# Layers 0 and 2 of a fused Flamingo kernel: attention rewritten around 32-row score products, softmax sums taken beside the values, and expert routing moved into the attention loop

## Chip, cores and metric

One core of one Trainium2 chip. The metric is device time of the whole kernel in microseconds (us), the median of several runs.

## What is computed

The input is 32 sequences of 64 tokens with 256 features (2048 tokens), and a context of 64 tokens with 128 features for each sequence. Eight parts run one after the other, each reading and updating `x`: four cross-attentions (x) and four mixtures of experts (f), called l0x, l0f, l1x, l1f, l2x, l2f, l3x, l3f. All is float32. The parts that the change rewrites:

```
l0x:  16 heads of 16; q = LN_head(ln(x) Wq + bq) * qn_w + qn_b
      keys 0..47 of a sequence: k = LN_head(c Wk' + b), v = c Wv' + b, one softmax over them
      keys 48..63: own weights Wkv_dca and own norms, a second softmax; the two results are added
      x += tanh(g) * (attention @ Wo + bo)
l2x:  32 heads of 8; q and k rotated by position (rope); one softmax over 64 keys
      x += tanh(g) * (softmax(q k / sqrt(8)) v @ Wout + bout)
l0f, l1f, l2f:  logits = ln(x) @ router; the best 2 of 8 experts; x += tanh(g) * sum of w_e * expert_e(ln(x))
```

## The kernel before

Tokens are 16 tiles of 128 (two sequences each), `x` stays in SBUF. Every part is one or more blocks in which each engine has its own hand-written instruction list and waits on semaphores; a barrier stands between blocks.

**Attention of layers 0 and 2** is `narrow_attention` (line 1830 on). For each tile it normalises x (bn_stats L200, bn_aggr L202 on VectorE, the power on GpSimd L220 and L223, apply L209), turns x and the context (L232, L235), projects q and k (L1900, L1903 bias, L1906, L1909 bias) and v (L1919). In layer 0, `centre_qk` subtracts each head's mean (L2141 to L2147), ScalarE squares (L2033), VectorE sums squares (L2153), GpSimd raises 128x32 values to -0.5 (L2109), VectorE scales (L2160). In layer 2 `rotate_qk` does the rope (L2172 to L2180). After turning q and k (L1925), `spread_keys` (L1876, half on VectorE and half on GpSimd) writes for every head a copy of the keys in which all rows but that head's are zero, so that one product with 128 rows gives the scores of eight heads, 512 columns (L1936). Then for each group of eight heads: maximum (L2186), subtraction (L2189), exponentials (L2054), sums (L2196 or L2208), reciprocal, in layer 0 the division (L2201), turning (L1950), copy (L2058), product with values (L1962), division in layer 2 (L2220), turning (L1974), projection (L1982) and the sum into x (L2228). The output bias is added to x by GpSimd (L2122). Each engine's order is one list per tile (`tile(i)`); layer 0 has 2 groups of heads, layer 2 has 4.

**Routing.** Of layers 0 and 2 it is a block of its own after the attention, `route_part` (L422 on): layernorm of all x, logits, two best experts, ranks, and 32 indirect scatters of the rows to DRAM (L517), after which `list_blocks` (L726 on) makes the list of 39 blocks of rows. Its SyncE list begins with `load_next`, the weights of the next attention. Layer 1 routes inside its attention loop instead (`normed_attention` with `routing`): each engine's order is written for a step n, in which jobs of several tiles stand interleaved; scatters are L697.

**Experts.** `expert_part`: SyncE loads each block of rows (L768), TensorE turns it (L790) and runs gate and up (L800), down (L819); GpSimd stores the result (L778). In layer 1 ScalarE's list begins with `load_next`. The next attention draws rows back by indirect DMA (L914) and adds them (L923).

**Setup.** DMAs of x, weights and gates, masks; ScalarE starts a DMA that clears 17.28 MB of row scratch in DRAM, and SyncE clears a second scratch in ten pieces during l0x (L1031). Rope factors are made before l2x.

Of the kernel before, what the change touches and what calls it, by code (L numbers as in the profile page):

```python
# [13 lines left out]
U32 = mybir.dt.uint32  # L14
# [6 lines left out]
P = 128  # L21
# [10 lines left out]
DRAWN = 4  # L32
XR = 4
# [38 lines left out]
def flamingo_kernel(nc, io, out, parts):  # L72
    ctx = ExitStack()
    with ctx:
# [40 lines left out]
        block_no = sb("block_no", [1, NB])  # L115
        scratch = [nc.dram_tensor(f"expert_rows_{n}", (SCRATCH_BLOCKS * P, DIM), F32, kind="Internal").ap() for n in range(2)]
# [123 lines left out]
        v_bias = attn_w[:, 4608:5120].rearrange("p (n d) -> p n d", n=2)  # L240
        out_bias = attn_w[:, 5120:5376]
# [11 lines left out]
        def load_l0x_vectors(sp):  # L253
            k, hd = "l0x", 16
            load(sp, k, row_bias[:, :], io["L0_xattn_bq"].unsqueeze(0))
            load(sp, k, out_bias, io["L0_xattn_bo"].unsqueeze(0).broadcast_to([P, DIM]))
            for half, name in enumerate(("L0_xattn_bk", "L0_xattn_bv")):
                src = io[name].rearrange("(h t d) -> t h d", t=2, d=hd)
                load(sp, k, k_bias[0:1, half * P:(half + 1) * P].rearrange("p (h d) -> p h d", d=hd), src[0:1])
                load(sp, k, v_bias[:, 0, half * P:(half + 1) * P].rearrange("p (h d) -> p h d", d=hd),  # L260
                     src[1:2].broadcast_to([P, P // hd, hd]))
            load(sp, k, k_bias[1:2, :], io["L0_xattn_bkv_dca"][0:DIM].unsqueeze(0))
            load(sp, k, v_bias[:, 1, :], io["L0_xattn_bkv_dca"][DIM:2 * DIM].unsqueeze(0).broadcast_to([P, DIM]))
# [3 lines left out]

        with nc.Block() as block:
# [44 lines left out]
            @block.scalar  # L314
            def _(act):
                if parts[0] == "l0x":
# [5 lines left out]
                    .then_inc(scratch_cleared, 16)  # L322

            @block.vector
            def _(dve):
# [3 lines left out]
                dve.tensor_scalar(quarter_g[:, :], tanh_g[:, 4:8], 0.25, None, ALU.mult).then_inc(gates_scaled, 1)  # L329

# [80 lines left out]
        def route_signals():  # L411
            S = counted
            return dict(stats=S("ln_stats", GROUP), aggr=S("ln_aggr", GROUP), var=S("ln_var", 1), rstd=S("ln_rstd", 1),
                        xn=S("xn_ready", GROUP), turned=S("x_turned", 1), xT=S("xT_ready", KC), logits=S("logits_ready", 1),
                        lg_in=S("logits_copied", 1), g_max=S("gate_max", GROUP), maxima=S("gate_maxima", GROUP),
                        lead=S("lead_taken", 1), lead_t=S("lead_tanh", 1), tops=S("tops_cast", 1), picked=S("experts_picked", 2),
                        chosen=S("experts_chosen", 1), counted_to=S("counts_carried", GROUP), ranked=S("ranks_ready", 1),
                        place=S("place_steps", 2), slots=S("slots_ready", 1), weights=S("gate_weights", 2))

        def route_part(layer, key, nw):  # L420

            wr = router[:, layer, :, :]
            s = route_signals()

            with nc.Block() as block:
                @block.sync
                def _(sp):
                    load_next(sp, key)

                @block.tensor
                def _(pe):
                    pe.wait_ge(weights_in[key], nw)

                    def turn(g):
                        for t in range(GROUP):
                            pe.wait_ge(sem(s["xn"]), at(s["xn"], g, t + 1))
                            if g >= 2 and t == 0:
                                pe.wait_ge(sem(s["xT"]), at(s["xT"], g - 2, KC))
                            for k in range(KC):  # L440
                                mm = pe.transpose((bank_t, bank_p)[g % 2][k][:, t * P:(t + 1) * P],
                                                  xn_all[:, g * GROUP + t, k * P:(k + 1) * P], ident[:, :])
                        mm.then_inc(sem(s["turned"]), 1)

                    def logits(g):
                        pe.wait_ge(sem(s["xT"]), at(s["xT"], g, KC))
                        if g >= 2:
                            pe.wait_ge(sem(s["lg_in"]), at(s["lg_in"], g - 2, 1))
                        for t in range(GROUP):
                            for k in range(KC):  # L450
                                mm = pe.matmul(bank_s[g % 2][:, t * EXPERTS:(t + 1) * EXPERTS],
                                               xT_all[:, g % 2, k, t * P:(t + 1) * P], wr[:, k, :],
                                               start=(k == 0), stop=(k == KC - 1))
                        mm.then_inc(sem(s["logits"]), 1)

                    def rank(g):
                        pe.wait_ge(sem(s["chosen"]), at(s["chosen"], g, 1))
                        if g >= 1:
                            pe.wait_ge(sem(s["place"]), at(s["place"], g - 1, 1))
                        pe.matmul(bank_o[:, 0:GROUP * EXPERTS], earlier[:, :], chose(g), start=True, stop=False)  # L460
                        pe.wait_ge(sem(s["counted_to"]), at(s["counted_to"], g, GROUP - 1))
                        pe.matmul(bank_o[:, 0:GROUP * EXPERTS], ones[:, :],
                                  carried[:, g * GROUP:(g + 1) * GROUP, :].rearrange("p t e -> p (t e)"),
                                  start=False, stop=True).then_inc(sem(s["ranked"]), 1)

                    def total():
                        pe.wait_ge(sem(s["counted_to"]), at(s["counted_to"], GROUPS - 1, GROUP))
                        pe.matmul(bank_y[:, 0:EXPERTS], ones[:, :], carried[:, TILES, :], start=True, stop=True)\
                            .then_inc(totals, 1)

                    turn(0)
                    turn(1)
                    for g in range(GROUPS):
                        logits(g)
                        if g + 2 < GROUPS:
                            turn(g + 2)
                        rank(g)
                    total()

                @block.scalar  # L480
                def _(act):
                    def copy(g):
                        act.wait_ge(sem(s["turned"]), at(s["turned"], g, 1))
                        if g >= 2:
                            act.wait_ge(sem(s["logits"]), at(s["logits"], g - 2, 1))
                        for k in range(KC):
                            act.activation(xT_all[:, g % 2, k, :], (bank_t, bank_p)[g % 2][k][:, :], ACT.Copy)\
                                .then_inc(sem(s["xT"]), 1)

                    def lead(g):  # L490
                        act.wait_ge(sem(s["lead"]), at(s["lead"], g, 1))
                        act.activation(leads_t[:, g, :], leads[:, g, :], ACT.Tanh, scale=0.5).then_inc(sem(s["lead_t"]), 1)

                    copy(0)
                    copy(1)
                    for g in range(GROUPS):
                        lead(g)
                        if g + 2 < GROUPS:
                            copy(g + 2)

                @block.gpsimd
                def _(pool):
                    def rstd(g):
                        pool.wait_ge(sem(s["aggr"]), at(s["aggr"], g, GROUP))
                        pool.tensor_tensor(vars_r[:, g, :], mvs_r[:, g, :, 1], ln_eps[:, :].broadcast_to([P, GROUP]), ALU.add)\
                            .then_inc(sem(s["var"]), 1)
                        pool.wait_ge(sem(s["var"]), at(s["var"], g, 1))
                        pool.tensor_tensor(rstds_r[:, g, :], vars_r[:, g, :], minus_half[:, 0:GROUP], ALU.pow)\
                            .then_inc(sem(s["rstd"]), 1)

                    def scatter(g):
                        pool.wait_ge(sem(s["slots"]), at(s["slots"], g, 1))
                        if g == 0 and layer == 0:
                            pool.wait_ge(scratch_cleared, 16)
# [2182 lines left out]
```

## Time and profile before

| | us |
|---|---|
| median of 3 runs | 2042.24 (2038.84 to 2046.19) |
| the profiled execution's own time | 2039.81 |
| its span | 2038.2 |
| TensorE (PE) busy in the span | 1680.6 (82%) |
| VectorE (DVE) busy | 1237.2 (61%) |
| GpSimd (POOL) busy | 746.9 (37%) |
| ScalarE (ACT) busy | 714.6 (35%) |
| mean granted TensorE clock, of full | 0.886 |

### The profile page before, as it was taken

The numbers are of one execution on the slowest core, as the hardware profiler recorded it, in microseconds if no ns is written. First come the engines' busy times: TensorE is split into PE (matmuls) and PEld (weight loads), VectorE is DVE, ScalarE is ACT, GpSimd is POOL, SyncE is SP. The second block draws the span as 40 slices with busy tenths as digits, with TensorE's granted clock in tenths as the row PEclk, the third lists the DMA queues.
The fourth block names the chain that finished last, engine by engine and source line by source line (L and its number), as shares of the span: only waits on it lengthen the run. The fifth ranks groups of instructions, "written<-read, shape, count | busy, mean of one in ns | idle before, by whom it ended". The sixth has DMA issues, their size and how long they took to land. (4 is left out here: it accounts for less than half of the span.)

```text
span 2038.2 us, 33530 instructions
## 1 busy us (share of the span) xinstructions
PE 1680.6 (82%) x11140; PEld 1195.0 (59%) x11140; DVE 1237.2 (61%) x2964; ACT 714.6 (35%) x2353; POOL 746.9 (37%) x911
## 2 busy tenths in 40 slices
PE   2788876588999999996993787777399799999986
PEld 1455545365666666764551454455266588888875
DVE  1688886244666666653335988997233465665554
ACT  1243331244566555561331343342033222222211
POOL 2566554334555555441113544442511211110000
PEclk9788885798999999997996888887599899999987
DMA  9523104334000000002215000003222110000001
GB/s 360 195 123 130 40 2 168 122 120 121 18 27 27 25 29 30 17 14 72 94 66 160 14 20 19 15 9 109 100 92 73 43 37 23 25 19 14 12 3 42
DMA packets 91580, 134.10 MB, mean 66 GB/s; under 512 B 19563, under 2 KB 77685, under 8 KB 88085
## 3 DMA queue, kind: packets, MB, share of 16 engines
q1 hardware_dynamic: 69888, 72.41, 10.9%
q0 software_dynamic: 14832, 40.52, 6.0%
q10 hardware_dynamic: 6692, 19.03, 2.4%
q8 instruction: 94, 1.54, 0.3%
q14 instruction: 74, 0.60, 0.1%
HBM read 66.51 MB, written 65.40 MB: 65 GB/s over the span
## 5 line engine op out<-in xcount | busy, mean ns | idle before, releaser
L1936 PE MATMUL bank_s<-qk_all,o_all 128*64 128x512 f32 x384 | 143.0, 879 | 70.6 <-DVE E L2189 50.7
L800 PE MATMUL bank_p<-ffn_w,E 128*128 x468 | 174.3, 496 | 0.5 <-issue 0.3
L883 DVE SCALAR_TENSOR_TENSOR E<-E,bank_p 128x128 f32<-128x128 f32 (+2 forms) x117 | 40.8, 349 | 218.9 <-ACT E L849 218.9
L778 POOL DMA_DIRECT2D expert_rows<-qk_all x117 | 63.4, 542 | 275.6 <-DVE qk_all L895 274.3
L1876 POOL TENSOR_TENSOR qk_all<-o_all,head_mask 128x512 f32<-128x512 f32 (+1 forms) x64 | 112.0, 1771 | 130.5 <-ACT o_all L2040 95.9
L1394 POOL TENSOR_TENSOR rnorm<-ssq_e,minus_half 128x4 f32<-128x4 f32 x128 | 134.7, 1052 | 10.1
L220 POOL TENSOR_TENSOR var<-mv,ln_eps 128x1 f32<-128x1 f32 x48 | 14.5, 302 | 328.0 <-DVE mv L202 328.0
L1634 PE MATMUL bank_y<-attn_w,o_all 128*128 128x256 f32 x512 | 118.0, 385 | 10.5 <-DVE o_all L1740 10.5
L1582 PE MATMUL bank_p<-xcT,attn_w 128*128 128x128 f32 x1024 | 123.3, 279 | 1.2 <-ACT xcT L1659 1.2
L1269 PE MATMUL bank_y<-attn_w,o_all 128*128 128x256 f32 x512 | 121.2, 380 | 1.2 <-DVE o_all L1484 1.2
L1582 PEld LDWEIGHTS bank_p<-xcT,attn_w 128*128 128x128 f32 x1024 | 119.8, 194 | 3.6 <-ACT xcT L1659 1.8
L2054 ACT ACTIVATE E<-E 128x512 f32<-128x512 f32 x96 | 60.5, 630 | 172.1 <-DVE E L2189 172.1
L1634 PEld LDWEIGHTS bank_y<-attn_w,o_all 128*128 128x128 f32 x512 | 94.9, 190 | 33.6 <-DVE o_all L1740 21.9
L1936 PEld LDWEIGHTS bank_s<-qk_all,o_all 128*64 128x64 f32 x384 | 31.8, 183 | 138.5 <-issue 115.6
L914 POOL DMA_INDIRECT drawn_rows<-expert_rows,slots_i x96 | 94.1, 980 | 40.8 <-issue 35.9
L1336 ACT ACTIVATE stage<-bank_p 128x128 f32<-128x128 f32 x344 | 90.9, 287 | 46.7 <-PE bank_p L1218 35.7
L790 PE MATMUL bank_t<-ident,PT 128*128 128x128 f32 x234 | 47.0, 284 | 70.0 <-DMA PT<-expert_rows 70.0
L800 PEld LDWEIGHTS bank_p<-ffn_w,E 128*128 128x128 f32 x468 | 82.1, 196 | 38.6 <-issue 26.4
L1269 PEld LDWEIGHTS bank_y<-attn_w,o_all 128*128 128x128 f32 x512 | 93.5, 190 | 18.9 <-issue 9.0
L1876 DVE TENSOR_TENSOR qk_all<-o_all,head_mask 128x512 f32<-128x512 f32 (+1 forms) x64 | 99.4, 1592 | 2.9 <-ACT o_all L2048 2.8
L1666 ACT ACTIVATE qk_all<-bank_p 128x512 f32<-128x512 f32 x64 | 38.2, 597 | 173.8 <-PE bank_p L1582 173.8
L790 PEld LDWEIGHTS bank_t<-ident,PT 128*128 128x128 f32 x234 | 33.5, 146 | 105.6 <-DMA PT<-expert_rows 71.5
(380 smaller groups left out, 4217.0 us busy)
## 6 DMA issues: line engine op xcount, KB each, us to landing
expert_rows<-ffn_w ACTq DMA_DIRECT2D x1, 17280.0 KB, 47.1
expert_rows<-ffn_w SPq DMA_DIRECT2D x10, 1728.0 KB, 5.7
PT<-expert_rows SPq DMA_DIRECT2D x117, 128.0 KB, 2.0
expert_rows<-qk_all POOLq DMA_DIRECT2D x117, 128.0 KB, 2.0
c_tok<-in_ctx_dram SPq DMA_DIRECT2D x64, 64.0 KB, 1.9
attn_w<-in_L_xattn_Wq_dram SPq DMA_DIRECT2D x2, 2048.0 KB, 7.8
attn_w<-in_L_xattn_Wo_dram SPq DMA_DIRECT2D x2, 2048.0 KB, 16.2
ffn_w<-in_L_ffn_Wd_dram SPq DMA_DIRECT2D x3, 1024.0 KB, 11.8
```

The costliest lines, as they stand in the source:

```text
L778: pool.dma_start(scratch_blocks[layer % 2][r], rows_out[:, j % RING, :]).then_inc(rows_stored[j % RING], 16)
L790: mm = pe.transpose(bank_t[j % 2][:, k * P:(k + 1) * P], rows_in[:, j % RING, k * P:(k + 1) * P], ident[:, :])
L800: mm = pe.matmul(bank_p[j % 2][:, 0:2 * hid], rowsT[:, j % 2, k, :], wgu[k][:, e, :], start=(k == 0), stop=(k == KC - 1))
L914: pool.indirect_dma_start(drawn_rows[:, i % DRAWN, n, :], None, scratch[(blocks_run[0] - 1) % 2], bass.IndirectOffsetOnAxis(slots_i[:, n, ...
L1269: mm = pe.matmul(bank_y[:, 0:DIM], OT[:, h, :], w2[:, h, :], start=(h == 0), stop=(h == 15))
L1336: ins = act.activation(stage[:, j % 2, h * P:(h + 1) * P], bank[:, h * P:(h + 1) * P], ACT.Square, accum_out=ssq[:, 4 * j + h:4 * j + h + 1])
L1394: pool.tensor_tensor(rnorm[:, c], ssq_e[:, c], minus_half[:, 0:4], ALU.pow).then_inc(sem(rn), 1)
L1582: mm = pe.matmul(bank_p[j % 2][:, h * P:(h + 1) * P], m[:, k, 4 * j + h, :], xcT[:, k, :], start=(k == 0), stop=(k == KC - 1))
L1634: mm = pe.matmul(bank_y[:, 0:DIM], OT[:, 8 * g + h, :], w2[:, 8 * g + h, :], start=(g == 0 and h == 0), stop=(g == 1 and h == 7))
L1876: eng.tensor_tensor(kb[:, f, b, :, :], qkT_n[:, 2 + f, b * SEQ:(b + 1) * SEQ].unsqueeze(1).broadcast_to([P, in_half, SEQ]), head_mask[:, 0 ...
L1936: mm = pe.matmul(bank_s[g % 2][rows, :], qkT_n[:, f, rows], kb[:, f, b, h0:h0 + 8, :], start=True, stop=True)
L2054: act.activation(E[:, g, :, :], E[:, g, :, :], ACT.Exp, scale=score_scale).then_inc(sem(ex), 1)
```

## The change

- `narrow_attention` is rewritten as lists by step n, like layer 1's, with jobs of up to nine tiles interleaved. TILES + 8 steps in layer 0, TILES + 9 in layer 2.
- Scores: a product uses 32 rows, which hold 2 heads (layer 0) or 4 (layer 2). ScalarE writes the keys as 2 or 4 masked copies while it evacuates the turned keys; `spread_keys` goes. In layer 0 a wait stands between the two 32-row quarters of a group of eight heads.
- Sums of exponentials: each pair of heads has two columns of ones (masked by key range) beside its values, so the product with the values gives sums too; the division comes after it, for both softmaxes of layer 0 apart, then their sum.
- Exponentials of group 0 (layer 0) and of groups 0 to 2 (layer 2) are one ScalarE instruction for each head and key range, with the negated maximum as bias, straight from PSUM; the last group keeps the subtraction on VectorE.
- Layer 0's Wq, Wk and their biases are centred once in setup, so `centre_qk` goes. The output bias is a product of one row; layer 0's value bias is folded into it.
- Routing of layers 0 and 2 runs in the loop; `route_part` goes.
- `load_next` stands first on ScalarE in every `expert_part`.
- Rope factors are made in the kernel's setup; `pos` is loaded there first on ScalarE's queue. Context rows of layer 0 come in four DMAs a tile.

```diff
-        def route_part(layer, key, nw):
...
+                if layer == 0 and i == 0:
+                    pool.wait_ge(scratch_cleared, 16)
...
-                    if layer == 1:
-                        load_next(act, key)
+                    if layer == 2:
+                        for r in range(XR):
+                            act.wait_ge(scattered[r], 16 * 2 * (TILES // XR) * (layer + 1))
+                    load_next(act, key)
...
+                    def score(i, g):
+                        pe.wait_ge(sem(qkT), at(qkT, i, 1))
...
+                        for c in range(quarters):
+                            q = quarters * g + c
+                            dims = slice(32 * q, 32 * q + 32)
+                            if c == 1:
+                                pe.wait_ge(sem(scores[g]), at(scores[g], i, 1))
+                            for f in range(2):
+                                place = (2 * c + f) * same * SEQ
+                                for b in range(2):
+                                    rows = slice(b * SEQ, (b + 1) * SEQ)
+                                    mm = pe.matmul(bank[rows, place:place + same * SEQ], qT_n[dims, f, rows],
+                                                   kb[dims, f, :, rows], start=True, stop=True)
+                            mm.then_inc(sem(scores[g]), 1)
...
+                                mm = pe.matmul(pv_bank(i, g)[rows, place * wide:(place + 1) * wide], PT[:, g, a, rows],
+                                               v_sp[:, b, pair, :], start=True, stop=True)
...
+                        pe.matmul(bank_y[:, 0:DIM], ones[0:1, :], out_row, start=True, stop=False)
...
+                    if split:
+                        for n in range(steps):
+                            on(route_turn, n - 5)
+                            on(turn_qk, n - 3)
+                            on(values, n - 4, 0)
+                            on(values, n - 4, 1)
+                            on(route_logits, n - 5)
+                            on(project_v, n - 3)
+                            on(score, n - 3, 0)
+                            on(turn_o, n - 4)
+                            on(turn_x, n - 1)
+                            on(score, n - 3, 1)
+                            on(project_o, n - 4)
+                            on(project_qk, n - 1)
+                            on(route_rank, n - 5)
+                            on(turn_probs, n - 3, 0)
+                            on(turn_probs, n - 3, 1)
...
+                        for h in range(8):
+                            for n, (a, e) in enumerate(segs):
+                                ins = act.activation(E[:, g, h, a:e], bank[:, h * SEQ + a:h * SEQ + e], ACT.Exp,
+                                                     bias=smax[:, g, n, h:h + 1])
...
+                        dve.reciprocal(inverse, part[:, :, 2 * hd:2 * hd + 2]).then_inc(sem(rec[g]), 1)
```

## Rows read from the trace of the kernel before

**Rows 1.** Stages: length, busy PE, PEld, DVE, ACT, POOL, clock, DMA, GB/s.

```profile
18.60:70.00 51.40, 25.20 (x64) 13.98 (x65) 16.81 (x41) 6.88 (x20) 17.39 (x14) 0.80 1.00 391
90.00:280.00 190.00, 159.81 (x964) 100.29 (x963) 159.52 (x352) 74.92 (x187) 115.20 (x80) 0.83 0.19 79
317.40:380.90 63.50, 26.20 (x114) 24.28 (x114) 29.68 (x170) 5.16 (x12) 36.15 (x40) 0.50 0.47 168
472.50:953.60 481.10, 455.25 (x3026) 309.67 (x3026) 298.78 (x752) 265.98 (x1249) 246.99 (x376) 0.97 0.12 34
1160.00:1320.00 160.00, 121.20 (x1039) 75.12 (x1037) 143.68 (x188) 60.24 (x126) 78.62 (x59) 0.86 0.06 18
1407.20:1470.40 63.20, 26.19 (x115) 24.29 (x115) 29.79 (x170) 5.17 (x12) 36.07 (x40) 0.50 0.45 154
```

**Rows 2.** Adds into x, l0x, l2x, l1x: least/mean/most ns, start range.

```profile
L2228 DVE SCALAR_TENSOR_TENSOR x<-bank_y,tanh_g,x x16: 472/476/485, 94.2 to 316.8; 128x256 f32<-128x256 f32 x16
...
L2228 DVE SCALAR_TENSOR_TENSOR x<-bank_y,tanh_g,x x16: 384/479/484, 1148.1 to 1406.7; 128x256 f32<-128x256 f32 x16
...
L1491 DVE SCALAR_TENSOR_TENSOR x<-bank_y,tanh_g,x x16: 483/484/485, 528.0 to 934.1; 128x256 f32<-128x256 f32 x16
```

**Rows 3.** Timeline of PE in stretches of l0x, l1x and l2x: start us, us.

```profile
78.25 1.92 PE L1936 MATMUL bank_s<-qk_all,o_all 128*64 128x512 f32 x8
80.09 0.44 PE L1974 MATMUL bank_t<-ident,o_all 128*128 128x128 f32 x2
...
183.37 0.60 PE L1925 MATMUL bank_t<-ident,qn 128*128 128x128 f32 x4
183.81 1.03 PE L1982 MATMUL bank_y<-attn_w,o_all 128*128 128x256 f32 x4
184.67 1.03 PE L1900 MATMUL bank_p<-attn_w,xcT 128*128 128x256 f32 x4
...
187.94 0.98 PE L1950 MATMUL bank_s<-ident,E 128*128 128x128 f32 x7
...
715.24 1.15 PE L1237 MATMUL bank_s<-qk_all 128*64 128x64 f32 x32
716.32 0.66 PE L1227 MATMUL bank_t<-ident,qn 128*128 128x128 f32 x4
...
1240.34 2.04 PE L1962 MATMUL bank_o<-o_all,PT 128*64 128x16 f32 x64
```

**Rows 4.** Groups by line and form in l0x (three) and l2x (the last).

```profile
L1876 DVE TENSOR_TENSOR qk_all<-o_all,head_mask 128x512 f32<-128x512 f32 x24 | 17.1, 749 | 0.0
...
L2109 POOL TENSOR_TENSOR rnorm<-ssq_e,minus_half 128x32 f32<-128x32 f32 x12 | 65.2, 5437 | 0.9
...
L2025 ACT ACTIVATE o_all<-bank_t 128x32 f32<-128x32 f32 x11 | 2.4, 218 | 0.0
...
L1876 DVE TENSOR_TENSOR qk_all<-o_all,head_mask 128x1024 f32<-128x1024 f32 x18 | 43.9, 2477 | 0.1
```

**Rows 5.** Timeline at the start of l0x, of SP's queue and of PE.

```profile
18.62 9.65 SPq L1012 DMA_DIRECT2D c_tok<-in_ctx_dram  x2
...
28.81 31.77 SPq L160 DMA_DIRECT2D ffn_w<-in_L_ffn_wi_dram  x4
...
69.27 0.37 PE L235 MATMUL bank_t<-ident,c_tok 128*128 128x128 f32 x1 [4.12 <-DMA c_tok<-in_ctx_dram]
```

**Rows 6.** Timeline between attention and experts, layers 0 and 1.

```profile
317.55 0.38 SPq L160 DMA_DIRECT2D attn_w<-in_L_xattn_Wq_dram  x1
...
319.79 11.71 SPq L160 DMA_DIRECT2D gcol<-in_L_xattn_gq_dram  x1
...
380.91 0.69 PE L790 MATMUL bank_t<-ident,PT 128*128 128x128 f32 x2 [28.03 <-DMA PT<-expert_rows]
...
951.37 0.46 ACTq L160 DMA_DIRECT2D pos<-in_fside_BxSx_dram  x1
...
953.62 0.69 PE L790 MATMUL bank_t<-ident,PT 128*128 128x128 f32 x2 [11.96 <-DMA PT<-expert_rows]
```

More of the change, by code:

```diff
@@ L32 @@
 DRAWN = 4
+MAIN = 48
 XR = 4
@@ L605, in routing @@
-        def routing(layer, key, nw, xn_r, xT_r):
+        def routing(layer, key, xn_r, xT_r):
             S = counted
@@ L1029, in tile @@
                     load_next(sp, key)
-                if key == "l0x" and 2 <= i < 12:
-                    sp.dma_start(pieces(scratch[1])[:, i - 2, :], ffn_w[:, 8192:8192 + ZEROS]).then_inc(other_cleared, 16)
             load_context(sp, 0, s, s["turned"])
@@ new lines, in by_chunk @@
+            def by_chunk(name, n=1, first=0, last=chunks):
+                return {g: S(name + ("" if g == 0 else f"_{g}"), n) for g in range(first, last)}
+            scores = by_chunk("scores_ready", quarters)
+            ex, p_turned, pT, pv = (by_chunk(n) for n in (
+                "exp_ready", "probs_turned", "probsT_ready", "pv_ready"))
+            smx, low = by_chunk("score_max", len(segs)), by_chunk("scores_lowered", first=by_head)
+            rec, scaled = by_chunk("sum_inverse", last=2 if split else 1), by_chunk("pv_scaled", last=2 if split else 0)
@@ new lines, in in_order @@
+            def in_order(*places):
+                return [(kind, n - late, *which) for n in range(steps) for late, kind, *which in places
+                        if 0 <= n - late < TILES]
+            if split:
+                steps = TILES + 8
+                turn_at = in_order((5, "route"), (3, "qk"), (3, "v"), (4, "o"), (1, "x"))
+                score_at = in_order((3, "scores", 0), (3, "scores", 1))
+                sum_at = in_order((5, "logits"), (4, "y"), (5, "rank"))
+            else:
+                steps = TILES + 9
+                turn_at = in_order((4, "x"), (6, "v"), (7, "route"), (6, "o"), (4, "qk"))
+                score_at = in_order((5, "scores", 0), (5, "scores", 1), (5, "scores", 2), (5, "scores", 3))
+                sum_at = in_order((7, "y"), (8, "rank"), (7, "logits"))
@@ L1887, in _ @@
+                    rows(0)
+                    rows(1)
+                    load_next(sp, key)
+                    for i in range(2, TILES):
+                        rows(i)
+                        if split and i < 12:
+                            sp.dma_start(pieces(scratch[1])[:, i - 2, :], ffn_w[:, 8192:8192 + ZEROS])\
+                                .then_inc(other_cleared, 16)
                 @block.tensor
                 def _(pe):
-                    def keys_of(part, b=None):
-                        return c_parts[:, part, 0 if b is None else 1 + b, :, :].rearrange("p r t -> p (r t)")
@@ new lines, in sum_parts @@
+                    def sum_parts(i):
+                        for g in range(2):
+                            dve.wait_ge(sem(scaled[g]), at(scaled[g], i, 1))
+                        if i >= 1:
+                            wait_turned(dve, "o", i - 1)
+                        both = o_parts.rearrange("p (q f n c) -> p q f n c", f=2, n=2, c=2 * hd)
+                        dve.tensor_tensor(o_sb.rearrange("p (f q c) -> p q f c", f=2, q=4), both[:, :, :, 0, :], both[:, :, :, 1, :],
+                                          ALU.add).then_inc(sem(o_in), 1)
@@ new lines, in _ @@
+                    for w, mean in rows:
+                        dve.tensor_reduce(mean, w, AX, ALU.add).then_inc(centred, 1)
+                    for n, (w, mean) in enumerate(rows):
+                        dve.wait_ge(centred, n + 1)
+                        dve.scalar_tensor_tensor(w, mean.unsqueeze(2).broadcast_to(list(w.shape)), -1.0 / hd, w, ALU.mult, ALU.add)\
+                            .then_inc(centred, 1)
+                    dve.wait_ge(cols, 4)
+                    dve.tensor_copy(out_row, bank_t[1][0:1, 0:DIM]).then_inc(cols, 1)
@@ L2399, in run_l3f @@
+            w_v = wkv[:, DIM:2 * DIM].rearrange("p (h d) -> p h d", d=hd)
+            narrow_attention(2, "l2x", hd, wq, [wkv[:, 0:DIM]], [[w_v[:, odd::2, :] for odd in range(2)]], wo,
+                             aw(6144, XR, DIM), aw(7168, 2, KC, P))
         def run_l3f():
```

1212 lines of the change are left out of this document (573 added, 639 removed).

## The prediction, made before the changed kernel was run

> **What bounds the kernel now.** I read the page first: TensorE is busy 82% of the span at a mean clock of 0.886, so the question is in which stages it is not the bound. The table by stage answers [rows 1]. In the steady part of l0x VectorE and TensorE are both busy 84% of 190 us, the clock at 0.83; in that of l2x VectorE is busy 90% and TensorE 76%. In l1x, whose lists are interleaved, TensorE is busy 95% at 0.97 and VectorE 62%. In the two routing blocks, 63 us each, no engine is busy over 57% and the clock is 0.50. The adds into x [rows 2] time the loops: l0x from 94.2 to 316.8, some 15.8 us a tile in the middle; l2x from 1148.1 to 1406.7, 19 to 20; l1x 27.9, with shorter last intervals. So in layers 0 and 2 the tile takes what VectorE's list and the hand-overs take, and TensorE fills its gaps.
>
> **TensorE's prices at full clock**, from starts, not durations [rows 3]. Four transpositions: 183.37 to 183.81, 0.11 each. Four records of 256 columns: 183.81 to 184.67, 0.216 each, so a 256-column product (two records) costs 0.43. Eight score records of 512 columns: 78.25 to 80.09, 1.84, half of 8 x 0.43: outputs on the two halves of PSUM's rows run side by side. Twelve records from 184.67 to 187.94, four of them of one or two rows, take 3.27 against 12 x 0.216 = 2.59: 0.34 more for each one-row or two-row product. L1237 has 32 records of 64 columns: 0.93 in pairs, 1.08 measured up to the next, and with the latency before it I take 0.25 for an episode on half the array. 64 value records of 16 columns: 1.95.
>
> **l0x, TensorE per tile after.** Transpositions: x and context 4, q and k 4, probabilities 8, o 2, routed row 2, 20 x 0.11 = 2.2. q and k: 6 products and 2 biases, 2.6 before the 0.34s. Values' projection, 0.86, half of before, since it now runs in pairs. Scores: 16 products of 128 columns, 1.7, as before. Values 0.96, output with its bias row 1.3, logits and ranks 0.8. Sum 10.4. Then the episodes: projection and values 0.25 each, three narrow products 3 x 0.34 = 1.0, and two groups of 32-row products. No row has a product of 32 rows. Bounds for a group: nothing if such a change is free, or below nothing if quarters overlapped (a rival); 1.3 if the halves don't pair (0.86 more) and the wait costs 0.4 besides; I take 0.3 to enter and 0.4 for the wait between quarters, in which the first must end and signal, nearer to the half-array episode of [rows 3]. That is 1.4. Total 13.3. As check, the same prices give 11.1 for the loop of before, where PE is busy 13.3 at 0.83 of the clock [rows 1], 11.0.
>
> **A rule against the change.** On the rows above, entering and leaving a half-array episode costs about 0.25. The Trainium skill, TensorEngine Tiling (Array Packing), Key Properties, says that a change of tiling mode, though not of tile, drains the engine. By it the episodes are a real cost here, 2.9 us in l0x and 2.55 in l2x; without any drain the two loops would be 16 x 5.4 = 87 us shorter on TensorE alone.
>
> **l0x, the others.** VectorE loses the copies of keys (2 x 0.75 [rows 4]), the mean and subtraction, both sums of exponentials, both divisions; it gains two scalings of parts with reciprocals, their sum, and routing: from 13.3 to 9.9. GpSimd keeps the power of 128x32 values, 5.4 [rows 4], loses two key copies of 1.2, and gets 2.6 of routing: 9.9 in all. ScalarE gets 16 exponentials for one group, which are 3.5 by the 218 ns of a small one [rows 4], and four masked key copies: 11.0 by durations, about 8 by starts, since small ones overlap. All are under 13.3. l1x's list sums to 27.3 and takes 27.9 [rows 2], so I add 0.5 for hand-overs: **13.8 a tile**.
>
> **l2x.** TensorE: 27 transpositions 2.9, q and k 1.3, values' projection 0.43, scores 3.4 (32 records of 256 columns in pairs), values 1.95, output 1.3, logits and ranks 0.75: 12.1. Four score episodes at 0.3, values and their projection 0.25 x 4, the bias row 0.34: 2.55. Total 14.6, **15.1 a tile**. VectorE loses 2 x 2.5 of key copies [rows 4], three of four subtractions and the sum of 2.3, and gains routing: 11.6 for some 17. ScalarE: 24 exponentials, 5.8 by durations, 3 by starts; 13.7 or 9.5 in all. GpSimd 6.7.
>
> **Start of l0x.** Setup gets the ropes (their VectorE steps stood in 6 us ahead of l2x) and `pos` in small pieces: 7 to 8 us. Centring, masks and the folded bias: 6 to 7 more, mostly beside the loads. But the third tile's context is behind SP's load of ffn_w (28.81 to 60.58), under the clearing of 17.28 MB, and lands near 69 [rows 5], with the DMA share at 1.00 up to 70 [rows 1]. This stands whatever setup does, so the first add moves little: 94.2 to about 92: the third tile is turned in step 3 of the list and the first add stands in step 4, some 1.7 periods or 23 us on. Twelve intervals of 13.8: 257.6; the last three shorten as in the old loops (13, 9, 9): last add near **289**, for 316.8.
>
> **To the experts.** In l1x, routed in its loop, the first expert transposition comes at 953.6, 19.5 after the last add at 934.1 [rows 2, 6]. `load_next` stands first on ScalarE there, but its issues are short. In layers 0 and 2 one issue takes 11.7 us on SP's queue (319.79 to 331.50, and the set some 14 [rows 6]). On ScalarE the copies of expert rows stand behind it: 14.4 - 2.8 of those that l1x has in its 19.5, 11.5 more. Bounds: nothing, if the long issue stems from SP's queue alone, and 14.4. What was 63 us of routing becomes 31: experts of layer 0 begin at 289 + 31 = 320, not 380.9: **61 us**.
>
> **l2x in time.** The ropes go, but the draws' indirect DMAs on GpSimd still pace the start: main loop 1 us earlier. It begins near 1088 on the scale of before. l1x begins at 472.5 and has its first add at 528.0, two of its periods; here a tile takes four steps, the first of them part empty, so I take 2.8 periods, 43 us: first add 1131 for 1148.1; 13 intervals of 15.1, then 13 and 10: last add 1350. Plus 19.5 and 11.8: 1381.6 for 1470.4, **89 us**. The scatters (32 x 1.0 us) lie in the loop on GpSimd, two a tile; uncovered they would be 2 us a tile. Output bias adds (0.7, 1.7 on GpSimd) were hidden and cost or save nothing. The SP list keeps the clearing in ten pieces; with four context DMAs a tile it issues some 2 us a tile, beside 13.8.
>
> **Sum.** 61 + 89 = 150, from the profiled run's 2039.8: **1890 us**. The median of the runs stood 2.4 above that execution; 1890 stands for both.
>
> **Rivals.**
> *Close engines (0.22).* ScalarE by durations is at 11.0 and 13.7, VectorE and GpSimd at 9.9 of 13.8, and each waits in order: a late copy stalls TensorE, whose clock then falls, as in l0x of before (0.83 with PE busy 84%). For: l2x has ScalarE at 13.7 of 15.1. Against: l1x at 0.97, with ScalarE busy 55%. At 1.2 to 1.9 more a tile, 31 tiles: 45 us, 1935.
> *Cheaper than thought (0.14).* The long issue does not hold ScalarE (-23), or the 32-row episodes cost a third of my price (-25): 1850 to 1867.
> *Row groups side by side (0.03).* Products on different rows of the array would overlap, scores fall to a quarter of their columns: 16 x (1.3 + 2.6) = 62 us, 1828. Against: all products of a quarter use the same 32 rows, a wait stands between the quarters in layer 0, and in layer 2 other work does. The Trainium skill (the same page, Theoretical Speedup) gives up to 4 times for a dimension of 32 or less; here the order of work prevents it.
> *Routing isn't hidden (0.03).* If the scatters or ranks hold the loop, the change does not do what it says: 2 x 25 us back, 1940.
> *Slower (0.03).* The waits within a tile (quarter to quarter, probabilities to values) open gaps such as the routing blocks have, where PE is busy 41% at clock 0.50 [rows 1]. The 31 tiles hold 31 x 14.4 = 446 us at full clock; the gain of 150 is gone when they run at a mean of 0.75 (446/0.75 = 595), 4.8 us more a tile. At 0.70 it would be 2080. Against: l1x of the same form at 0.97.
>
> **Numbers.** The main case has 0.55. Its own range is 1870 to 1910. Down to 1845 lies the cheap case, up to 1945 the close engines and the routing. About 0.3% is what a measurement of this kernel can tell from no change. Slower takes the last rival's 0.03, within 0.3% hardly a case, 0.01; faster 0.96.
>
> **What would show it.** Adds 13.8 apart in l0x and 15.1 in l2x, first near 92, last near 289. Clock 0.95 or more in both loops. No L1876, L2141 rows. VectorE busy some 72% and 77% of the loops. Last add to first expert transposition 31 us, with an 11 to 12 us issue on ScalarE's queue in it. Score episodes 0.3 to 0.7 longer than their columns. l1x, l3x and l3f unchanged within 3 us. The prediction is wrong if a period is over 15.3 or 16.5, if TensorE's idle there is before a wait for ScalarE or GpSimd, or if the first add is past 105.

## The result and the profile after

The changed kernel takes 1990.57 us (median of 4 runs, 1979.95 to 1995.55) against 2040.97: ratio 0.9742, interval 0.9699 to 0.9786. The forecast was 1890, range 1845 to 1945. The direction is right, the gain a third of what was forecast.

The stages of the changed kernel, in the table by stretch, columns as in [rows 1]: l0x in its steady part, l0x to experts, l1x, l2x in its steady part, l2x to experts.

```profile
100.00:300.00 200.00, 198.44 (x1492) 143.02 (x1492) 102.75 (x365) 111.49 (x346) 105.62 (x89) 0.75 0.18 69
326.00:350.00 24.00, 5.97 (x20) 4.35 (x19) 8.25 (x34) 0.60 (x2) 7.72 (x9) 0.50 0.40 146
448.50:907.80 459.30, 449.46 (x3014) 305.44 (x3014) 291.33 (x722) 265.49 (x1247) 241.94 (x370) 0.99 0.11 32
1110.00:1380.00 270.00, 270.00 (x2104) 191.33 (x2102) 141.59 (x417) 156.68 (x540) 66.89 (x96) 0.73 0.08 25
1390.00:1413.00 23.00, 4.29 (x16) 3.58 (x16) 7.63 (x34) 0.60 (x2) 5.75 (x7) 0.50 0.38 139
```

TensorE is busy 99% of l0x and all of l2x, and its granted clock there is 0.75 and 0.73. In l1x, which the change leaves alone, it is busy 98% at 0.99. VectorE is at 51% and 52% of the two loops, ScalarE at 56% and 58%. So the interleaving does what it is built for: no engine makes TensorE wait. And yet the clock is lower than in the loops of before, which had gaps and a clock of 0.83 and 0.86 [rows 1].

The adds into x in l0x and in l2x, answering to [rows 2]:

```profile
L2249 DVE SCALAR_TENSOR_TENSOR x<-bank_y,tanh_g,x x16: 483/484/484, 87.3 to 327.7; 128x256 f32<-128x256 f32 x16
...
L2249 DVE SCALAR_TENSOR_TENSOR x<-bank_y,tanh_g,x x16: 483/484/485, 1109.7 to 1389.7; 128x256 f32<-128x256 f32 x16
```

In l0x they are 15.5 and 18.6 us apart in turn, 17.1 on average; in l2x 17, 20 and 21, on average 19.4. The sum of the gain, stage by stage between the two profiled spans (2038.2 and 1993.9):

| stretch | before | after | difference |
|---|---|---|---|
| start to last add of l0x | 316.8 | 327.7 | +10.9 |
| to the first expert transposition | 64.1 | 22.9 | -41.2 |
| experts, to first add of drawn rows in l1x | 91.7 | 97.9 | +6.2 |
| l1x and its experts, to l2x's first draw | 616.6 | 613.3 | -3.3 |
| l2x to its last add | 317.5 | 327.9 | +10.4 |
| to the first expert transposition | 63.7 | 23.7 | -40.0 |
| experts, to first add of drawn rows in l3x | 153.6 | 163.0 | +9.4 |
| l3x and l3f | 414.2 | 417.5 | +3.3 |

All that was gained is the two routing blocks. Both rewritten loops are slower than before, with the routing now in them: 240.4 us from the first add of l0x to its last for 222.6, and 280.0 for 258.6 in l2x.

This is what TensorE does before the clock falls, in one tile of l0x (timeline, start us, us). The granted clock is 1.00 from 193.2 to 200.0, then 0.50 to 203.4.

```profile
194.04 0.61 PE L517 MATMUL bank_y<-router,PT 128*128 128x8 f32 x4
194.58 1.09 PE L1852 MATMUL bank_t<-attn_w,o_all 128*64 128x128 f32 x16
195.60 1.37 PE L1884 MATMUL bank_s<-qk_all,o_all 32*64 32x128 f32 x16
196.91 0.44 PE L1915 MATMUL bank_t<-ident,o_all 128*128 128x128 f32 x2
197.18 0.38 PE L1823 MATMUL bank_t<-ident,xn 128*128 128x128 f32 x2
197.40 0.38 PE L1825 MATMUL bank_t<-ident,c_even 128*128 128x128 f32 x2
197.71 1.37 PE L1884 MATMUL bank_o<-qk_all,o_all 32*64 32x128 f32 x16
199.02 0.69 PE L1921 MATMUL bank_y<-attn_w,ones 1*128 1x256 f32 x2
199.64 1.75 PE L1923 MATMUL bank_y<-attn_w,o_all 128*128 128x256 f32 x4
```

There is no gap in it. There is a run of work that uses little of the array: 8 columns moved, 64 columns of weights, 32 rows, one row. From the start of its first record to the next record of another kind, a group of scores takes 1.30 at full clock (forecast 0.86 + 0.7, the entry included) and a product of one row 0.62 (forecast 0.43 + 0.34, with what its neighbours lose).

Between attention and experts, ScalarE's queue and TensorE, answering to [rows 6], first of layer 0, then of layer 2:

```profile
344.08 13.07 ACTq L165 DMA_DIRECT2D gcol<-in_L_xattn_gq_dram  x1
357.18 0.57 ACTq L165 DMA_DIRECT2D gcol<-in_L_xattn_gk_dram  x1
...
350.60 0.69 PE L672 MATMUL bank_t<-ident,PT 128*128 128x128 f32 x2 [14.97 <-DMA PT<-expert_rows]
353.46 0.69 PE L672 MATMUL bank_t<-ident,PT 128*128 128x128 f32 x2 [2.17 <-DMA PT<-expert_rows]
358.32 2.07 PE L682 MATMUL bank_p<-ffn_w,E 128*128 x4 [4.16 <-ACT E L724]
...
1406.94 15.37 ACTq L165 DMA_DIRECT2D mask_u<-in_mask_BxS_bf_dram  x2
...
1422.87 3.78 PE L682 MATMUL bank_p<-ffn_w,E 128*128 x4 [7.11 <-ACT E L724]
```

The long issue is no shorter on ScalarE's queue than it was on SyncE's, and the gate product waits for the copy behind it. Why it is long stays open: the issue right behind it, `gcol` from `gk`, has the same 128 pieces of 4 bytes and takes 0.57 us.

### The profile page after: what moved, and what is told of

Its sections match the earlier page's. It is cut to its first block and busy times, and to the rows that moved or that the text cites. A ratio compares the mean times of both kernels' runs of the same rounds, so it can differ in the third digit from the quotient of the medians.

```text
span 1993.9 us, 36468 instructions
## 1 busy us (share of the span) xinstructions
PE 1773.1 (89%) x12158; PEld 1292.8 (65%) x12158; DVE 1008.6 (51%) x2815; ACT 822.7 (41%) x2939; POOL 613.8 (31%) x871
## 5 line engine op out<-in xcount | busy, mean ns | idle before, releaser
L682 PE MATMUL bank_p<-ffn_w,E 128*128 x468 | 176.3, 501 | 11.3 <-ACT E L724 11.3
L490 POOL TENSOR_TENSOR route_s<-route_s,ln_eps 128x1 f32<-128x1 f32 x48 | 10.8, 224 | 288.6 <-DVE route_s L486 288.6
L2048 ACT ACTIVATE E<-bank_s,smax 128x64 f32<-128x64 f32 (+2 forms) x432 | 87.6, 341 | 2.5 <-DVE smax L2201 2.4
L2115 POOL TENSOR_TENSOR rnorm<-ssq_e,minus_half 128x32 f32<-128x32 f32 x16 | 87.1, 5443 | 1.4 <-POOL ssq_e L2111 0.2
L1098 PEld LDWEIGHTS bank_t<-ident,qn 128*128 128x128 f32 x512 | 61.0, 143 | 39.9 <-issue 29.6
L1884 PE MATMUL bank_s<-qk_all,o_all 32*64 32x128 f32 (+1 forms) x696 | 83.2, 366 | 4.0 <-ACT qk_all L2009 1.6
L1321 DVE TENSOR_TENSOR qn<-bank_p,rnorm 128x512 f32<-128x512 f32 x86 | 59.1, 687 | 54.6 <-POOL rnorm L1265 54.6
## 6 DMA issues: line engine op xcount, KB each, us to landing
ffn_w<-in_L_ffn_Wd_dram SPq DMA_DIRECT2D x3, 1024.0 KB, 13.1
```

Of the source, the lines that this page charges most:

```text
L682: mm = pe.matmul(bank_p[j % 2][:, 0:2 * hid], rowsT[:, j % 2, k, :], wgu[k][:, e, :], start=(k == 0), stop=(k == KC - 1))
L1884: mm = pe.matmul(bank[rows, place:place + same * SEQ], qT_n[dims, f, rows], kb[dims, f, :, rows], start=True, stop=True)
L2048: ins = act.activation(E[:, g, h, a:e], bank[:, h * SEQ + a:h * SEQ + e], ACT.Exp, bias=smax[:, g, n, h:h + 1])
L2115: pool.tensor_tensor(rnorm[:, :], ssq_e[:, :], minus_half[:, 0:32], ALU.pow).then_inc(sem(rn), 1)
```

## The experiments

Two theories stood at first. **R**: the clock falls for products of few rows, with 32 rows or one. **N**: it falls for all narrow work alike, also with 64 weight columns or 8 moved columns, and for the waits. In the diffs a minus is the changed kernel, and `...` stands for lines left out.

**e1: scores with 128 rows.** The scores are then sums over four quarters of heads.

```diff
-  mm = pe.matmul(bank[rows, place:place + same * SEQ], qT_n[dims, f, rows],
-                 kb[dims, f, :, rows], start=True, stop=True)
+  mm = pe.matmul(bank[rows, place:place + same * SEQ], qT_n[:, f, rows],
+                 kb[:, f, :, rows], start=True, stop=True)
```

> Each score product of layers 0 and 2 reads all 128 rows of q and of the masked keys instead of 32; number, columns and places of the products and every wait stay. The scores are then sums over four quarters of heads, so what is computed differs. Theory R (the clock falls because 32-row products fill little of the array): granted clock in both loops goes from 0.75 to over 0.9, the period of the adds in l0x from 17.1 to some 14 and in l2x from 19.4 to some 15.5, the kernel about 16 x 3 + 16 x 4 = 110 us shorter, near 1880. Theory N (it falls because a third of the list is work that takes little of TensorE, whatever its rows: 64-column weights, 8-column and one-row products, waits): clock stays within 0.03 of 0.75, the time within 15 us of 1990.

Measured 1860.34 us (ratio to before 0.9119, interval 0.9104 to 0.9134): 130 us under the changed kernel, for the same products at the same places. The steady parts of l0x and l2x of this run, by stretch:

```profile
100.00:260.00 160.00, 156.80 (x1583) 118.38 (x1584) 106.59 (x383) 117.37 (x370) 108.68 (x91) 1.00 0.22 82
1060.00:1240.00 180.00, 180.00 (x1898) 132.52 (x1896) 128.70 (x383) 144.55 (x497) 60.39 (x89) 1.00 0.11 35
```

The clock is 1.00 in both, the adds are 13.0 and 14.25 apart. A score group takes 1.26 to 1.31 us, as at full clock in the changed kernel, so its own price did not change: the tile runs at the other clock. The wait between quarters and the changes between 64 and 128 weight columns are still there, so they don't take the clock by themselves. This also gives the periods at full clock, 13.0 and 14.25, where the prediction had 13.8 and 15.1.

**e2: no one-row and two-row bias products**, so the three biases are missing from what is computed.

```diff
-  pe.matmul(bank[:, 0:DIM], ones[0:1, :], row_bias[0:1, :], start=False, stop=True)
...
-  mm = pe.matmul(bank[:, DIM:2 * DIM], key_side[:, :, :], k_bias, start=False, stop=True)
...
-  pe.matmul(bank_y[:, 0:DIM], ones[0:1, :], out_row, start=True, stop=False)
```

> The products of one and two rows (bias of q, of k, of the output) are left out in layers 0 and 2, so the three biases are missing from what is computed. At full clock they cost 0.62, 0.62 and 0.62 us a tile in l0x and 0.62 in l2x. Theory R: the clock stays, the kernel gains 16 x 2.5 us / 0.75 at most in work, some 40 to 50 us. Theory N: the clock also rises by a few hundredths, gain 60 or more. If neither holds and these products stand where another wait rules, under 20.

Measured 1869.4 us (0.9178, 0.9151 to 0.9206), 121 less than the changed kernel. Theory R had named far too little; theory N had the gain (60 or more), but a rise of the clock by a few hundredths only. In work the 64 products are 64 x (0.43 + 0.33) = 49 us at full clock (the 0.33 is measured in e11). The other 72 is the clock: 0.94 in l0x from 100 to 240 and 0.90 in l2x from 1040 to 1240. Since a one-row product is few-row work too, theory R should have said so. The score products stayed at 32 rows and the clock is 0.94, so in the changed kernel no single kind has taken the clock alone.

**e3: the next weights' loads on SyncE, after eight loads of rows.**

```diff
   for j in range(NB):
+      if j == RING and layer != 1:
+          load_next(sp, key)
       load_rows(j)
...
-  load_next(act, key)
+  if layer == 1:
+      load_next(act, key)
```

> The next weights' loads of layers 0 and 2 are issued by SyncE after its first eight loads of rows instead of standing first on ScalarE. If ScalarE's issue of 13 to 15 us is what holds the first gate products (idle of 4.2 and 7.1 us before them, stretch of the experts 6.2 and 9.4 us longer than before), the kernel is 10 to 16 us shorter. If SyncE's issue then holds row loads instead, the difference is within 5 us, and TensorE idles before a transposition of rows.

Measured 1987.41 us (0.9782, 0.9717 to 0.9848), not told apart from the changed kernel. The trace shows why. In layer 0 the first gate product comes 19.5 us after the last add instead of 30.6, but then:

```profile
353.07 1.12 PE L684 MATMUL bank_p<-ffn_w,E 128*128 x4
367.57 0.69 PE L674 MATMUL bank_t<-ident,PT 128*128 128x128 f32 x2 [13.38 <-DMA PT<-expert_rows]
```

SyncE's issue of 12.47 us keeps the ninth load of rows back, and a block of layer 0's experts takes under 2 us, so eight do not last. From last add to the first draw's add layer 0 takes 124.3 us for 120.8. In layer 2, with wider experts, a block takes 3 us, eight nearly cover the issue (3.38 us of idle where layer 0 has 13.38), and that stretch is 176.7 for 186.7. The two expectations came true, each for one layer; in the whole, the second.

**e4: the disputed kinds of product by themselves**, after the kernel, with dense products of 128 rows (here L2693) between them.

```diff
+  dense(60)
+  for i in range(180):
+      b = i % 2
+      pe.matmul(bank_s[i // 4 % 2][b * SEQ:(b + 1) * SEQ, 0:P], attn_w[0:32, b * SEQ:(b + 1) * SEQ], attn_w[0:32, 1024:1152], start=True, stop=True)
+  dense(80)
+  for i in range(180):
+      b = i % 2
+      pe.matmul(bank_s[i // 4 % 2][b * SEQ:(b + 1) * SEQ, 0:P], attn_w[:, b * SEQ:(b + 1) * SEQ], attn_w[:, 1024:1152], start=True, stop=True)
...
+  for i in range(180):
+      q = i % 4
+      pe.matmul((bank_s[0], bank_p[0], bank_p[1], bank_y)[q][0:64, 0:P], attn_w[32 * q:32 * q + 32, 0:SEQ], attn_w[32 * q:32 * q + 32, 1024:1152], start=True, stop=True)
```

> After the unchanged kernel TensorE alone runs stretches of one kind of product, nothing else to do, 17 to 35 us of dense 128-row products between them: 32 rows by 64 columns of weights, 128 by 64, value-like (128 by 64, 68 columns moved), one row, transpositions, 8 columns moved, and 32-row products that go round the four row groups. Theory R: granted clock 0.5 in the 32-row and one-row stretches, 1.0 in the 128-row ones with 64 weight columns. Theory N: 0.5 also in the stretches with 64 weight columns and with 8 moved columns. If row groups run side by side, the last stretch moves a product in under half the time of the first stretch's; the time of the kernel is some 400 us more, which says nothing.

This kernel ran once. The timeline gives the length of the first six stretches:

```profile
2024.24 35.50 PE L2698 MATMUL bank_s<-attn_w 32*64 32x128 f32 x360
...
2097.08 19.87 PE L2702 MATMUL bank_s<-attn_w 128*64 128x128 f32 x360
...
2151.61 28.62 PE L2706 MATMUL bank_p<-attn_w 128*64 128x68 f32 x960
...
2214.90 30.78 PE L2709 MATMUL bank_o<-attn_w 1*128 1x256 f32 x80
...
2282.13 32.91 PE L2712 MATMUL bank_y<-ident,attn_w 128*128 128x128 f32 x300
...
2349.42 36.17 PE L2715 MATMUL bank_y<-attn_w 128*128 128x8 f32 x180
```

And the table by stretch the granted clock, in this order: 32 rows; 128 rows by 64 weight columns; 68 columns moved; one row; transpositions; 8 columns moved; 32 rows going round the four row groups.

```profile
2024.20:2059.60 35.40, 35.40 (x361) 35.10 (x360) 0.00 (x0) 0.00 (x0) 0.00 (x0) 0.55 0.01 1
...
2097.10:2116.80 19.70, 19.70 (x361) 19.61 (x360) 0.00 (x0) 0.00 (x0) 0.00 (x0) 1.00 0.01 2
...
2151.70:2180.10 28.40, 28.40 (x960) 28.39 (x960) 0.00 (x0) 0.00 (x0) 0.00 (x0) 1.00 0.02 4
...
2214.90:2245.50 30.60, 30.60 (x81) 23.76 (x80) 0.00 (x0) 0.00 (x0) 0.00 (x0) 0.56 0.00 1
...
2282.20:2314.80 32.60, 32.60 (x301) 32.60 (x300) 0.00 (x0) 0.00 (x0) 0.00 (x0) 1.00 0.00 1
...
2349.50:2385.30 35.80, 35.80 (x181) 35.80 (x179) 0.00 (x0) 0.00 (x0) 0.00 (x0) 0.53 0.00 1
...
2422.10:2432.00 9.90, 9.90 (x361) 9.81 (x360) 0.00 (x0) 0.00 (x0) 0.00 (x0) 1.00 0.02 5
```

TensorE is busy all the time in every one of them. Alone, 32-row products, one-row products and products that move 8 columns lose the clock (the 0.55 is 1.00 at the start of the stretch and 0.50 from 2027.6 on); 64 weight columns, 68 moved columns and transpositions keep it. So neither theory holds as it was put: R left out the 8 moved columns, N took in the 64 weight columns. In numbers, a record of 32 rows and one of 128 rows move the same columns, but 360 of them last 35.5 us and 19.9 us. In the last stretch the row groups run side by side: 360 records in 9.8 us, 0.027 each. That is half of the 0.055 of the 128-row stretch, whose records run in pairs, and a quarter of the 0.109 of the transpositions, which move 128 columns one at a time. The clock stays at 1.00, though for a stretch of 9.9 us only.

The Trainium skill, TensorE: Matmul & The Clock Gate, Part 1 (The HAM clock gate), says that the gate is set by how busy TensorE has been. The trace does not agree where products are narrow: busy 100% of 35.4 us at a clock of 0.55; the measurement decides. The same page of the Trainium skill, Part 3 (Packing small matmuls), says that products on different row groups run at once, and this the bench bears out: 0.027 us a record for 0.055.

**e5: biases as products of 128 rows.** A cleared 128-row region gets the bias in row 0 (the two key biases in rows 0 and 1); same result.

```diff
-  pe.matmul(bank_y[:, 0:DIM], ones[0:1, :], out_row, start=True, stop=False)
+  pe.matmul(bank_y[:, 0:DIM], ones[:, :], wide_out, start=True, stop=False)
```

and likewise for the biases of q and k.

> The one-row and two-row bias products of layers 0 and 2 become products of 128 rows whose other rows are zeros: same result, 0.43 us at full clock for 0.62. Theory R (rows in use decide the clock): as without them, clock near 0.9 in both loops for 0.75 and 0.73, and 64 products of 0.43 us more than in the run without biases (1869): near 1895. Theory W (in that run the clock rose because the list got shorter, not because of the rows): the clock stays at 0.75, the gain is 64 x 0.2 / 0.75 = 17 us, near 1973.

Measured 1894.45 us (0.9293, 0.9268 to 0.9318), where 1895 was expected by rows and 1973 by a shorter list alone. So filling rows with zeros gave 96 us. Some 20 of them are the products' own price, which e11 gives at full clock against e1 (1840.24 for 1860.34); the other 76 are the clock. The same list runs at two rates here: five intervals of the adds in l0x are 13.1 to 13.8 us, then seven are 12.1. In two stretches of the loops:

```profile
100.00:240.00 140.00, 138.52 (x1390) 115.65 (x1390) 96.00 (x340) 103.95 (x330) 98.15 (x83) 0.95 0.24 95
1070.00:1250.00 180.00, 180.00 (x1685) 132.41 (x1683) 116.08 (x343) 126.27 (x435) 57.53 (x85) 0.88 0.11 33
```

**e6: in l0x, quarters of both groups in turn**, on other rows of the array and in other banks, with the turning of o and of x between first and second quarters.

```diff
-  on(score, n - 3, 0)
+  on(score_quarters, n - 3, 0)
   on(turn_o, n - 4)
   on(turn_x, n - 1)
-  on(score, n - 3, 1)
+  on(score_quarters, n - 3, 1)
```

> In l0x only, the first quarters of both groups of heads are issued in turn (other rows of the array, another bank), then the turning of o and x, then both second quarters, where the changed kernel does a whole group at a time with a wait between its quarters. Columns and results stay. By the stretch of the bench in which row groups take turns (0.027 us a record for 0.055 in pairs), score episodes of l0x fall from 2 x 1.30 to some 2 x 0.65 us a tile, and the wait between quarters is covered by transpositions: 1.3 to 1.8 us of 17.1 a tile, with the clock rising since 32-row work halves: l0x 25 to 45 us shorter, l2x unchanged, near 1955. If row groups gain nothing within a loop, within 8 us of 1990.

Measured 1927.68 us (0.9459, 0.9418 to 0.95), 63 less than the changed kernel, where 25 to 45 were expected. The last add of l0x is at 271.3 for 327.7, the clock from 100 to 240 is 0.98, the period mostly 12.3. In l2x, left alone, it is 0.74 from 1070 to 1250. The scores now take 2 x 0.60 us a tile for 2 x 1.30, some 22 us in all; the rest is the clock, whose part the estimate took too small again.

**e7: e5 and e6 together.**

> Both edits above. If each acts by its own share of narrow work, l0x runs at a clock over 0.95 with a period of 11.5 to 12.5 us, bounded then by VectorE, ScalarE and GpSimd (10 to 11 each); l2x as with wide biases alone. Near 1875.

Measured 1867.15 us (0.9164, 0.9137 to 0.9192). l0x has a period of 11.3 at 0.99, a little under the range expected, its last add at 248.5.

**e8: as e7, and in l2x quarters 0 and 1, and 2 and 3, in turn.**

> As above, and in l2x quarters 0 and 1, and 2 and 3, are issued in turn too, where each stood alone before. Score episodes of l2x fall from 4 x 1.0 to 2 x 1.0 us a tile at full clock, the clock there goes over 0.95: period 12.5 to 13.5 for 19.4, if no engine waits for the later scores: near 1840. If the later scores hold VectorE and ScalarE, whose lists expected them one at a time, the period stays over 15 with TensorE idle before a turning of probabilities.

Measured 1854.72 us (0.9084, 0.9059 to 0.9109). Not the hoped 1840: the period of l2x is 15.3, as the second branch had it (over 15), and TensorE now waits, but not before a turning of probabilities, as that branch had it:

```profile
1158.81 1.09 PE L1926 MATMUL bank_s<-qk_all,o_all 32*64 32x256 f32 x16
1160.86 0.58 PE L517 MATMUL bank_y<-router,attn_w 128*128 128x8 f32 x4 [0.95 <-DVE route_s L552]
1161.82 0.69 PE L1958 MATMUL bank_t<-ident,o_all 128*128 128x128 f32 x2 [0.38 <-DVE o_all L2284]
1162.29 1.06 PE L1864 MATMUL bank_t<-ident,qn 128*128 128x128 f32 x4
```

From 1070 to 1230 TensorE idles 9.5 us before the product with the router (L517), for VectorE's routing, and 3.7 before the turning of o (L1958), for VectorE's division. VectorE, whose list still takes the groups one after the other, idles 30.8 us of these 160 for scores before it finds their maxima, and the routing and the division stand behind that in its list. The clock is 0.88 from 1070 to 1250. An order of VectorE's list to go with the pairs was not tried, so that this is the cause is read from the trace and not shown.

**e9: e1 without the wait between quarters**, which 128-row products don't need. With 32-row products the wait cannot be left out, since both quarters write one bank from different row groups; that was not tried on the chip.

```diff
-  if c == 1:
-      pe.wait_ge(sem(scores[g]), at(scores[g], i, 1))
```

> Score products of 128 rows as in the first run (other sums than the reference's), and the wait between the two quarters of a group in layer 0 taken away, which 128-row products do not need. It prices that wait alone at full clock, against that run: 32 waits in l0x. By my estimate of 0.4 us each, period of l0x 13.0 to 12.2, kernel 12 us shorter, near 1848. If the drain is hidden behind the queue, within 3 us of 1860. l2x unchanged.

Measured 1856.22 us (0.908, 0.9055 to 0.9104), which can't be told from e1's 1860.34. In the trace a group of scores takes 0.97 and 1.02 for 1.26 and 1.31 of e1, so the wait is 0.29 us each time, and the period 12.7 for 13.0: part of the 0.58 comes back as a wait for ScalarE's copy before the turning of x (0.16 us idle in the tile looked at). Forecast was 0.4 a group.

**e10: e8 with layer 2's loads on SyncE**, as in e3 for that layer alone.

> The paired kernel with the next weights' loads of layer 2 alone issued by SyncE after its first eight loads of rows. In the third run that shortened layer 2's stretch from the last add of the attention to the first draw's add of the next by 10 us (186.7 to 176.7) and did nothing in layer 0. Here the clock is steadier, so the time should show it: 8 to 12 us under 1854.7, near 1845. If the gain of the third run came from elsewhere, within 3 us.

Measured 1844.99 us (0.9034, 0.9018 to 0.9049), the fastest version with the full result: 196 us under the kernel before, 146 under the changed one. It is 9.7 us under e8, of which the trace shows 7.0 from the last add to the first draw's add in layer 2: 178.2 for e8's 185.2.

**e11: wide biases and 128-row scores together** (scores again summed over quarters).

> Wide biases and score products of 128 rows together (other sums than the reference's): no product of layers 0 and 2 with few rows is left, only those with 64 weight columns and the routing's with 8 moved columns. Theory R: clock 0.99 to 1.00 in both loops; period of l0x 13.0 - 0.6 = 12.4, that of l2x 14.25 - 0.2 = 14.05; near 1848. If the clock still falls in l2x, the 8-column products do it.

Measured 1840.24 us (0.9013, 0.8991 to 0.9035). The clock is 1.00 in l0x and 0.99 in l2x, periods 12.0 and 13.9. Against e1, at the same clock, that is 1.0 us for three bias products and 0.35 for one: a product of one or two rows costs 0.33 to 0.35 more than one of 128 rows. Its own two records show 0.19 of it (0.62 for 0.43); the records on either side of it start later too. The routing's 8-column products, still there, cost no clock when nothing else is narrow:

```profile
100.00:240.00 140.00, 137.81 (x1474) 116.44 (x1470) 100.78 (x359) 110.60 (x355) 104.92 (x86) 1.00 0.23 88
1060.00:1230.00 170.00, 168.94 (x1871) 129.13 (x1871) 121.57 (x368) 134.07 (x465) 59.46 (x87) 0.99 0.11 36
```

## Why the prediction was wrong

**The step that failed** is the one that summed both loops "at full clock" and expected "Clock 0.95 or more in both loops", because l1x, of the same form, has 0.97. The runs showed 0.75 and 0.73 there, with TensorE busy 99% and more. The prediction took the clock to follow from how closely TensorE's work stands. The check on the loops of before fitted that: 11.1 us of work against 13.3 x 0.83. e1 changes nothing but the rows of the score products, and 130 us come back: more than the 100 by which the forecast missed. The one-row products are as much part of the cause: e5 changes nothing but them, and 96 us come back. The rival "Slower" had the right quantity, a clock of 0.75 over 31 tiles, and the wrong reason, gaps; it got 0.03. By its arithmetic the clock alone would have taken the gain of 150; it took 135 (spans of 1993.9 and 1859.0) out of a gain of 180. That a gain of 50 was left comes from the next point, and not from the forecast's reasoning.

**Against full clock the sum was 30 us too high**, by e1 (1860). The periods were 13.0 and 14.25, not 13.8 and 15.1: the wait between quarters costs 0.29 and not 0.4, and the half microsecond added for hand-overs was not needed. The 0.34 for a product of one or two rows was right (0.33 to 0.35 by e11 against e1).

**The start of l0x** was near: first add at 87.3 for 92; l2x's first add comes 47.9 after its first draw's add, for 43 from the start of its loop, most of it at half clock.

**Routing in the loop** was right: no wait of TensorE for it in l0x or l2x, and the blocks of 63 us become 22.9 and 23.7. The 11.5 us for the weights' issue on ScalarE was placed before the first transposition and is behind it: first transpositions come 22.9 and 23.7 after the last adds, where 31 was forecast, and first gate products 30.6 and 33.2. The experts' stages are 6.2 and 9.4 longer in turn. Together the gain is 35.0 and 30.6 us, where some 33 each was forecast, so the miss lies in the loops: some 28 and 56 us shorter were forecast, and they are 10.9 and 10.4 longer. Its lower bound, a long issue that stems from SyncE's queue alone, is out: 13.07 us on ScalarE in layer 0 against 11.71 on SyncE before (12.47 in e3). In layer 2 the prediction counted one issue of 11.7 as well; there it is two mask loads, 15.37 together on ScalarE.

**The other engines** were no bound, as forecast: VectorE 51%, ScalarE 56% of l0x. (The old l0x was read as 15.8 a tile in the middle; its intervals are 15.8 and 16.4, on average 16.1, which changes no term of the sum.) "Close engines" did not come; in l0x of e7, at 11.3 a tile, they are close: ScalarE 82%, VectorE 73%, GpSimd 76% (100 to 240).

**Row groups side by side** was rightly excluded for the list as written, and is worth having: e6, e7 and e8.

**The rule weighed in the prediction**, from the Trainium skill, TensorEngine Tiling (Array Packing), Key Properties, is that a change of tiling mode drains the engine. The trace is in line with it: 0.20 us from the last pair of records of a score episode to the next record, for 0.10 from pair to pair. But e1 shows that its price is small beside the clock: with 128-row products at 64 weight columns the same 0.20 is still there, and the clock is 1.00.

What stays open: how much of each kind of narrow work a loop can hold before the clock goes. The runs show three cases (narrow bias products and 32-row scores, 0.73 to 0.75; the bias products alone, 1.00, or the scores alone, 0.88 to 0.95; neither, 0.99 to 1.00), and not where between them it turns. Nor does the amount in a tile settle it: in e2 the same list of l2x first has adds 13.9 us apart, at a clock of 0.97 (1040 to 1140), and later mostly 17.0 apart, at 0.83 (1140 to 1240).

## What to carry to other kernels

When a list makes TensorE dense, ask of each product how many rows of the array it fills, and look for the granted clock in that stretch, not only for the busy share: products of one row and of 32 rows can cost the work around them half its speed for a time (0.50 for 1.00 from 200.0 to 203.4). Filling the rows with zeros, or putting products of different row groups in turn into different banks, gave 96 and 63 us here for short edits. A slow issue holds whichever of the two engines it stood on here, so put it where the work already loaded outlasts it (e10).

## What was not expected of the hardware

- Busy 100% and a granted clock of 0.55 with 32-row products, 0.56 with one-row products and 0.53 with 8 columns moved, against 1.00 with 64 weight columns and with 128x128 transpositions (e4).
- Four row groups in turn: 0.027 us a record of 128 columns at clock 1.00, four starting within 0.02 us (e4).
- A 128-row bias product is cheaper than a one-row one, clock aside: 0.43 us for 0.62 in its own records (e5, e1), and 0.33 to 0.35 less of a tile (e11 against e1).
